# Cross-attention on eight cores: smaller first loads, an overflow guard from maxima, an fp32r residual, and another order of the context products

**Trace summary.** One profiled execution on the slowest core, in us unless ns is written; L12 is line 12 of the kernel. 1 busy time (PEld: TensorE's weight loads), 2 busy tenths in 40 slices (PEclk: granted clock), 3 DMA queues, 4 the chain that ended last, 5 costly groups with the idle time before them and its releaser, 6 DMA issues.

```text
span 68.6 us, 1199 instructions; the slowest of 8 cores (67.5 to 68.6 us)
## 1 busy us (share of the span) xinstructions
PE 53.5 (78%) x384; PEld 24.5 (36%) x384; DVE 29.5 (43%) x78; ACT 36.4 (53%) x46; POOL 3.8 (6%) x11
## 2 busy tenths in 40 slices
PE   0999739988997698999999899898959999911000
PEld 0334127425343222535522212322419668800000
DVE  2000002069800550842488889883607028566000
ACT  2500040679779989985966996987950005040000
POOL 4400000000000000000000000000000006060000
PEclk9999999999999999999999999999999999999755
DMA  0797898100000000000000000000000000043000
GB/s 0 195 259 155 181 236 324 69 0 0 0 0 0 0 0 10 0 0 0 0 10 0 0 0 0 10 0 0 0 0 0 0 10 0 0 153 123 30 19 10
DMA packets 1721, 3.07 MB, mean 45 GB/s; under 512 B 176, under 2 KB 688, under 8 KB 1712
## 3 DMA queue, kind: packets, MB, share of 16 engines
q1 hardware_dynamic: 1712, 2.96, 16.1%
HBM read 2.43 MB, written 0.52 MB: 43 GB/s over the span
## 4 chain that ended last, share of the span: by engine, by line
PE 53%; ACT 14%; DMA 11%; issue 8%; POOL 1%; DVE 1%; SPq 1%; ACTq 0%; DVEq 0%; POOLq 0%
PE scores L276 18%; PE pv L293 16%; ACT probs L450 12%; DMA inputs<-packed 11%; PE scores L319 5%; PE pv L255 3%; PE scores L326 2%; PE scores L321 2%; PE scores L228 2%; PE pv L221 2%; PE pv L305 1%; POOL rstd L701 1%; PE pv L228 1%; SPq L193 1%; ACT k_rows L441 1%
## 5 line engine op out<-in xcount | busy, mean ns | idle before, releaser
L450 ACT ACTIVATE probs<-scores 128x1024 f32<-128x1024 f32 x32 | 31.0, 1024 | 6.2 <-PE scores L276 5.9
L293 PE MATMUL pv<-probs,v_ones 128*32 128x512 f32 (+1 forms) x160 | 16.2, 514 | 0.8 <-ACT probs L450 0.8
L276 PE MATMUL scores<-q_high,k_parts 32*128 32x512 f32 x48 | 6.1, 492 | 1.4 <-ACT probs L450 1.4
L293 PEld LDWEIGHTS pv<-probs,v_ones 128*32 128x32 f32 x160 | 4.0, 108 | 7.4 <-issue 6.4
L424 ACT ACTIVATE squares<-scores 128x257 f32<-128x257 f32 x4 | 1.5, 386 | 8.4 <-PE scores L326 8.4
L276 PEld LDWEIGHTS scores<-q_high,k_parts 32*128 32x128 f32 x48 | 2.4, 181 | 9.9 <-issue 9.9
L331 PE MATMUL pv<-warm 128*128 128x512 bf16 x10 | 4.4, 626 | 1.9 <-DVE warm L648 1.9
L558 DVE STREAM_TRANSPOSE turned<-pv 128x512 f32<-128x512 f32 (+1 forms) x5 | 3.0, 606 | 5.5 <-PE pv L293 5.5
L701 POOL TENSOR_TENSOR rstd<-var,minus_half 128x1 f32<-128x1 f32 x4 | 2.1, 548 | 57.0 <-ACT squares L424 57.0
L276 PE MATMUL scores<-q_rows,k_rows 16*128 16x512 f32 x32 | 4.6, 637 | 0.6 <-ACT probs L450 0.6
L276 PE MATMUL scores<-q_low,k_parts 16*128 16x512 f32 x48 | 5.0, 393 | 0.0
(11 more groups left out here) (61 smaller groups left out, 53.2 us busy)
## 6 DMA issues: line engine op xcount, KB each, us to landing
inputs<-packed SPq DMA_DIRECT2D x4, 256.0 KB, 7.9
inputs<-packed SPq DMA_DIRECT2D x1, 390.0 KB, 3.7
inputs<-packed SPq DMA_DIRECT2D x1, 384.0 KB, 6.1
inputs<-packed SPq DMA_DIRECT2D x1, 320.0 KB, 8.7
vectors<-vectors_in SPq DMA_DIRECT2D x1, 256.0 KB, 6.4
out<-result SPq DMA_DIRECT2D x1, 256.0 KB, 2.3
out<-result SPq DMA_DIRECT2D x2, 128.0 KB, 1.9
```

Of the source, the lines that this page charges most:

```text
L276: last = nc.tensor.matmul(score_bank(n, j), keys[:, kt * P:(kt + 1) * P], queries, start=i == 0, stop=i == terms - 1)
L293: last = nc.tensor.matmul(context_bank(g, q0, q1)[LANES * j:LANES * (j + 1)], v_ones[:, kt, GROUP * g + j, :], probs[:, n % PROBS, j, q0:q ...
L450: nc.scalar.activation(probs[:, n % PROBS, 2 * part:2 * part + 2, :], scores[:, s % SLOTS], ACT.Exp, scale=SCORE_SCALE).then_inc(probs_rea ...
```

**Old kernel.**

| what | value |
|---|---|
| time, median of 3 runs | 70.87 us (70.75 to 70.97) |
| time of the profiled execution | 71.41 us |
| its span (slowest core; all cores 67.5 to 68.6) | 68.6 us |
| busy: PE, ACT, DVE, POOL | 53.5, 36.4, 29.5, 3.8 us |
| starts of the score products of steps 0, 4, 5, 9, 15 | 11.81, 21.39, 23.91, 34.15, 47.83 us |
| ACT: 32 exps of 128x1024 | 1024 ns each, 31.0 us in all |
| ACT: k_rows, q_rows bias of 128x512 | 0.69 us each |
| PE: projection of 128x256 in fp32, both parts | 1.03 to 1.13 us |
| PE: four half attends of four heads each | 1.86 to 1.93 us for two sets |
| DVE, 128x512: transpose, fp32r subtraction, cast | 0.71, 0.69, 0.43 us |
| DVE, 128x256: fp32 or fp32r tensor_scalar, scalar_tensor_tensor | 0.35, 0.48 us |
| DVE: x_biased, 128x512 tensor_scalar | 0.48 us each |
| DVE: bn_stats, bn_aggr | 0.42, 0.16 us each |
| last output product, start and end | 59.26, 60.29 us |
| guard's last instruction | starts 63.54 us |

**Reference program.**

```python
# x: (8, 512, 256), ctx: (8, 512, 256), 16 heads of 16
Q = (x @ Wq.T + bq)            # split into heads; K and V likewise from ctx
scores = einsum('bhqd,bhkd->bhqk', Q, K) / sqrt(16)
context = einsum('bhqk,bhkd->bhqd', softmax(scores), V)
y = context @ W_o.T + b_o + x
return (y - mean(y)) / sqrt(var(y) + 1e-5) * ln_gamma + ln_beta
```

**Patch.** The first loads carry half of the queries each (x_0 and x_1 are now the two halves of the 512 queries, each with both parts of the contraction), the second block's query weights come with the first load, and the query projections are made by halves ahead of the first scores. V takes its bias where it is copied from PSUM. The guard is taken from the largest absolute values of k_rows and q_rows: a product of maxima, summed per head on TensorE after step 12, and compared on VectorE. In steps 7 to 15 one attend follows each score product; attends 10 and 11 follow the loop, and then those of group 3, by query halves. The exp of the last step is split by query halves instead of by head pairs. The residual x plus bias is split into fp32r parts, so that its product with the centring matrix is four fp32r products a tile instead of two fp32 ones; all four tiles' first products stand ahead of all last ones. The fallback and its buffers are changed too; they do not run here.

```diff
-WARM_UP = 10
+WARM_UP = 6
...
-PIECES = (("w_q0", D), ("columns", 12), ("x_0", S), ("x_1", S), ("w_k0", D), ("ctx_0", S), ("ctx_1", S),
-          ("w_v", C * D), ("w_k1", D), ("w_q1", D), ("w_o", C * D), ("ident", P))
-LOADS = (("w_q0", "x_0"), ("x_1", "w_k0"), ("ctx_0", "ctx_0"), ("ctx_1", "ctx_1"), ("w_v", "w_v"), ("w_k1", "w_q1"),
-         ("w_o", "ident"))
-VECTORS = ("gamma", "beta")
+PIECES = (("w_q0", D), ("w_q1", D), ("columns", 8), ("x_0", S), ("w_k0", D), ("ctx_0", S), ("x_1", S), ("ctx_1", S),
+          ("w_v", C * D), ("w_k1", D), ("w_o", C * D), ("ident", P), ("head_sum", HEADS // BLOCKS))
+LOADS = (("w_q0", "x_0"), ("w_k0", "ctx_0"), ("x_1", "x_1"), ("ctx_1", "ctx_1"), ("w_v", "w_k1"), ("w_o", "head_sum"))
...
-        q0_bank, k0_first_bank, k0_second_bank = scores[:, 2, 0, :], scores[:, 2, 1, 0:HALF], pv[:, 1, 0:HALF]
-        block1_bank = pv[:, 1, :]
+        q0_banks = scores[:, 2, 0, 0:HALF], scores[:, 2, 1, 0:HALF]
+        k0_banks = pv[:, 1, 0:HALF], pv[:, 1, HALF:S]
+        q1_bank, k1_bank = pv[:, 0, :], pv[:, 1, :]
...
+            def load(first, last):
                 sp.dma_start(inputs[:, columns(first, last)], packed[:, columns(first, last)]).then_inc(loaded[first], 16)
-            sp.dma_start(vectors[:], vectors_in.partition_broadcast(P)).then_inc(vectors_loaded, 16)
+            for first, last in LOADS[:5]:
+                load(first, last)
+            sp.dma_start(vectors[:, 0:1], vectors_in[0:1].partition_broadcast(P)).then_inc(v_bias_loaded, 16)
+            for first, last in LOADS[5:]:
+                load(first, last)
+            sp.dma_start(vectors[:, 1:], vectors_in[1:].partition_broadcast(P)).then_inc(vectors_loaded, 16)
...
+            def project(bank, w, source, half, done=None):
                 for c in range(C):
-                    last = nc.tensor.matmul(bank, qk_w[n][:, c], cT[half][:, c], start=c == 0, stop=c == C - 1)
-                return last
+                    last = nc.tensor.matmul(bank, w[:, c], source[half][:, c], start=c == 0, stop=c == C - 1)
+                if done is not None:
+                    last.then_inc(done, 1)
+            def project_q0(half):
+                pe.wait_ge(x_loaded[half], 16)
+                project(q0_banks[half], qk_w[Q0], xT, half, q_projected[half])
             def project_k0(half):
-                if half == 0:
-                    pe.wait_ge(w_loaded[K0], 16)
                 pe.wait_ge(ctx_loaded[half], 16)
-                project_keys((k0_first_bank, k0_second_bank)[half], K0, half).then_inc(k_projected[half], 1)
-            def project_k1(half):
-                if half == 0:
-                    pe.wait_ge(w_loaded[K1], 16)
-                    pe.wait_ge(k_biased[K0_SECOND], 1)
-                last = project_keys(block1_bank[:, half * HALF:(half + 1) * HALF], K1, half)
                 if half:
-                    last.then_inc(k_projected[K1_WHOLE], 1)
+                    pe.wait_ge(k_biased[FIRST], 1)
+                project(k0_banks[half], qk_w[K0], cT, half, k_projected[half])
+            def project_q1(half):
+                pe.wait_ge(x_loaded[half], 16)
+                project(q1_bank[:, half * HALF:(half + 1) * HALF], qk_w[Q1], xT, half, q_projected[WHOLE] if half else None)
+            def project_k1():
+                pe.wait_ge(w_loaded[K1], 16)
+                pe.wait_ge(k_biased[SECOND], 1)
+                for half in range(2):
+                    project(k1_bank[:, half * HALF:(half + 1) * HALF], qk_w[K1], cT, half, k_projected[WHOLE] if half else None)
             def project_v(t):
                 bank = pv[:, t // 2, t % 2 * D:(t % 2 + 1) * D]
                 if t == 0:
                     pe.wait_ge(v_w_loaded, 16)
+                    pe.wait_ge(q_biased[WHOLE], 1)
...
-                pe.wait_ge(probs_ready, 2 * n + 2)
+                pe.wait_ge(probs_ready, 2 * n + 1 + half if n == STEPS - 1 else 2 * n + 2)
                 if g == 0:
                     pe.wait_ge(v_ready, max(kt + 1, 2))
                 elif n == T:
-                    pe.wait_ge(bias_summed, 1)
+                    pe.wait_ge(v_ready, T)
+                elif n == 2 * T:
+                    pe.wait_ge(bound_found, 1)
...
+            def find_bound():
+                pe.wait_ge(product_ready, 1)
                 pe.wait_ge(o_w_loaded, 16)
-                pe.wait_ge(v_ready, T)
-                for m in range(C):
-                    for c in range(C):
-                        last = nc.tensor.matmul(block1_bank[:, m:m + 1], o_w[:, c, m * P:(m + 1) * P], v_bias[:, c:c + 1],
-                                                start=c == 0, stop=c == C - 1)
-                last.then_inc(bias_multiplied, 1)
-            def sum_sound():
-                pe.wait_ge(sound_found, 1)
-                pe.wait_ge(power_ready, 1)
-                nc.tensor.matmul(pv[0:1, 0, 0:1], sound_rows[:], minus_half[:], start=True, stop=True).then_inc(
-                    sound_summed, 1)
+                pe.wait_ge(pv_copied, 1)
+                for b in range(BLOCKS):
+                    last = nc.tensor.matmul(pv[0:1, 0, b * 8:(b + 1) * 8], peak_product[:, b:b + 1], head_sum,
+                                            start=True, stop=True)
+                last.then_inc(bound_summed, 1)
...
-                    nc.tensor.matmul(y_bank[t], x_biased[:, c, rows], centre[:, c], start=c == 0, stop=False)
+                    for part in (x_high, x_low):
+                        nc.tensor.matmul(y_bank[t], part[:, t // 2, c, in_half], centre[:, c],
+                                         start=c == 0 and part is x_high, stop=False)
...
-            project_q(0)
+            project_q0(0)
+            project_q1(0)
             project_k0(0)
+            project_q0(1)
+            project_q1(1)
+            score(0)
             project_k0(1)
-            score(0)
+            score(1)
             project_v(0)
-            score(1)
+            score(2)
             project_v(1)
-            score(2)
-            project_k1(0)
             score(3)
-            project_k1(1)
+            project_k1()
             score(4)
-            project_q(1, (0,))
+            attend(0)
             score(5)
-            project_q(1, (1,))
+            project_v(2)
             score(6)
-            attend(0)
-            project_v(2)
-            score(7)
-            attend(1)
             project_v(3)
-            done = 2
-            for n in range(8, STEPS):
+            for n in range(7, STEPS):
                 score(n)
-                if n == 8:
-                    multiply_bias()
-                for _ in range(2 if n % 2 else 1):
-                    if done < STEPS - T:
-                        attend(done)
-                        done += 1
-            for kt in range(T):
-                attend(STEPS - T + kt, 0)
-            pe.wait_ge(x_ready, 1)
+                attend(n - 6)
+                if n == 12:
+                    find_bound()
+            attend(10)
+            attend(11)
+            for half in range(2):
+                for n in range(STEPS - T, STEPS):
+                    attend(n, half)
+            pe.wait_ge(x_split, 1)
             pe.wait_ge(centre_ready, 1)
             pe.wait_ge(context_low, 1)
             pe.wait_ge(o_w_split, 1)
-            output_first(0, 0)
-            output_first(0, 1)
-            for kt in range(T):
-                attend(STEPS - T + kt, 1)
-            output_last(0, 0)
-            output_last(0, 1)
-            output_first(0, 2)
-            output_first(0, 3)
-            output_last(0, 2)
-            output_last(0, 3)
-            sum_sound()
+            for t in range(T):
+                output_first(0, t)
+            for t in range(T):
+                output_last(0, t)
...
+            for half in range(2):
+                act.wait_ge(q_projected[half], 1)
+                nc.scalar.activation(q_rows[:, 0, half * HALF:(half + 1) * HALF], q0_banks[half], ACT.Identity,
+                                     bias=qk_bias[:, Q0:Q0 + 1]).then_inc(q_biased[half], 1)
             for s in range(2 * STEPS):
                 n, part = divmod(s, 2)
-                if s == 8:
-                    act.wait_ge(k_projected[K1_WHOLE], 1)
-                    nc.scalar.activation(k_rows[:, 1], block1_bank, ACT.Identity,
-                                         bias=qk_bias[:, K1:K1 + 1]).then_inc(k_biased[K1_WHOLE], 1)
-                elif s == 12:
-                    act.wait_ge(q_projected[1], 1)
-                    nc.scalar.activation(q_rows[:, 1], block1_bank, ACT.Identity,
-                                         bias=qk_bias[:, Q1:Q1 + 1]).then_inc(q_biased[1], 1)
-                act.wait_ge(scores_ready, s + 1)
+                if s == 0:
+                    act.wait_ge(q_projected[WHOLE], 1)
+                    nc.scalar.activation(q_rows[:, 1], q1_bank, ACT.Identity,
```

(150 more changed lines are left out.)

133 lines of the change are left out of this document (58 added, 75 removed).

**Outcome.** The kernel now needs 3.2% less time.

The changed kernel took 68.76 us (68.23 to 69.60, 4 runs) beside 70.88 us (70.75 to 70.97) for the kernel before: ratio 0.968, interval 0.960 to 0.975. The median is of all four executions, while the ratios in this document leave out executions in a slower state, here the one of 69.60 us.

A forecast was written before the change was run, and what follows sets the result against it. Prediction: loading, TensorE in turn with ScalarE's exponentials, and VectorE behind them set the end. 70.87 + 0.7 (loading) + 0 (loop and after) - 1.4 (end) = 70.2, plus 0.1 for warm-up: 70.3 us, range 68.8 to 72.0.

The forecast's parts named there:

- The forecast's 1.4 us for the end: End of the kernel: with the guard known early, flag reads and ending follow the last result directly; -1.4 us.
- the 4.9 us behind the flag: End of the kernel before: flag reads and ending that followed the guard's being known at 63.68 us; 4.9 us.
- The forecast's +0.7 us for loading: Before the first scores: waiting for x's second half, about 126 KB further, then two 1.0 us projections; about +0.7 us.
- fewer warm-up products 0.1 us: Start of the kernel: an allowance for fewer warm-up products, 0.1 us added to the sum.
- Loop and what follows it: First score to last output product: loop gains and the work past it add up to about 0, 48 us as before.
- Both halves of the second key projection in one step: In the loop: both halves now stand in one step, costing +0.4 us.
- Past the loop: From step 15's scores to the last output product: leftover attends, cheaper residual product and TensorE's stall, +3.1 us.
- The stall on VectorE: Past the loop: TensorE waits about 2.3 us while VectorE does 3.3 us of other work before emptying group 2's bank.
- the residual's product: Past the loop: from 0.86 us a tile in fp32 to four fp32r products at 0.12 us each; -1.5 us for four tiles.
- The leftover attends: Past the loop: attends left over from the loop, worth about 2.3 us more.
- its way to slower: Past the loop: VectorE's queue is 1 us longer than reckoned, idle TensorE returns at its lower clock; gives 72.2 us.
- the forecast had set this at zero: From the end of the last output product to the last result: no change, 0 us.

**Why the forecast had the side right and the size wrong.**

**The main cause: the flag is known early, and TensorE's branch on it no longer ends the program.** In the kernel before, the flag was known at 63.68 us, 1.45 us after the last result, and all engines branched on it then. The branch took 45 ns on ScalarE, but 3.4 us on TensorE, and VectorE went on 3.8 us after its own; the span ended at 68.6 us, 6.4 us after the last result. In the changed kernel TensorE's branch starts at 59.3 us beside the last products, and the span ends 3.5 us after the last result. Two runs show what this is worth. The kernel before, with the guard left out and its flag set at the start, took 68.14 us against 70.60 (ratio 0.964, 0.958 to 0.971), as much as the whole change gains (0.968); about 0.7 of these 2.5 us lie outside the spans, as told at the end of this part. The changed kernel, with nothing but the guard's last comparison moved behind the last result, took 69.94 us against 68.76 (ratio to the kernel before 0.990 against 0.968): TensorE's branch, then from 64.5 us on, reached the barrier last, at 68.1 us. That run puts back the late branch and not the guard's own 1.45 us, so it gives the smaller number, 1.2 us by the medians and 1.6 us by the ratios.

**The forecast's 1.4 us for the end was mis-sized; 2.9 us was measured in the span, and 2.5 us in the time of the run that changed only this.** It took the 4.9 us behind the flag for a fixed piece that follows whatever comes last. The cost belongs to engines: TensorE's share starts when TensorE's own work and the flag are there, and once the flag is early it lies beside the layer norm. The stores take the end instead, as with the early flag alone the last one had landed only at 65.9 us, 3.8 us after the last result. The Trainium skill, page "Runtime: NRT & Kernel Launch", section "Instruction fetch mechanics", says that a taken branch to a target outside the window already fetched has to fetch it by DMA before execution goes on; the trace agrees in that only on TensorE and VectorE do some 3 to 4 us pass from a branch to the next instruction, but no run here shows that they are this fetch.

**The forecast's +0.7 us for loading was mis-sized: +3.35 us on the slowest core.** It took the change's first loads for 126 KB more ahead of the first scores and for two projections at full pace, gave fewer warm-up products 0.1 us, and a later start of TensorE behind a larger first load nothing. The first load, which had grown from 390 to 516 KB, let TensorE begin at 5.1 to 5.5 us on cores 0, 2, 5 and 6, but at 7.1 to 7.8 us on cores 1, 3, 4 and 7: one core of every pair is late. Six warm-up products end at 4.6 us, so TensorE stood idle for up to 3.2 us, and from the first to the thirteenth matmul it took 4.4 to 5.3 us on the late cores, against 2.7 us at full pace. On core 3 the granted clock was 0.66 and 0.71 in these stretches, on the way between the two levels of 1.2 and 2.4 GHz; on core 7 the clock's row shows 1.00 while the matmuls run at half pace, so there the durations have to be read. The pause alone does not explain the slow pace. Behind six warm-up products the first four projection matmuls took 1.4 to 2.05 us on 22 of 24 cores in three profiled kernels, on one of them after a pause of only 0.16 us, and 1.10 us on the other two; behind ten they took 1.03 to 1.25 us on 14 of 16 cores in two kernels, though the pauses went up to 1.66 us. With the first load at 388 KB and ten warm-up products every core began by 6.10 us at full pace, the latest first scores came at 12.49 us instead of 15.16, and the kernel took 67.07 us (ratio to the kernel before 0.952). The late start thus takes 1.1 to 1.7 us away from the change, by the ratios and by the medians. How much is the size's and how much the warm-up's is open: with ten warm-up products alone, a core that began as late as 7.80 us and kept full pace had its first scores at 12.31 us, and one that began at 7.16 us and fell to half pace at 13.40. The Trainium skill's "HBM Reference", section "Specifications (TRN2)", says that the two cores of a pair share one memory's bandwidth; the trace's early and late core in each pair fits that, but no run here gave a core the memory alone.

**Loop and what follows it were forecast to cancel; from the first scores to the last output product the kernel gained 2.14 us.** The loop gained 3.85 us: steps 5 to 9 went from 10.2 to 8.0 us, and steps 9 to 15 from 13.7 to 12.0 us, with one attend (a step's product with V) in each. The gain of steps 5 to 9 is in three steps that took 2.80, 2.73 and 2.70 us: two held an attend and a V projection, the third an attend and the bias product. With the second query projection moved ahead and the bias product gone, each step holds one such piece. The step that had held half of the query projection took about 2.0 us even before. Both halves of the second key projection in one step cost nothing: the first five steps took 12.10 us before and 12.17 after (+0.4 was forecast). Past the loop +3.1 us was forecast and 1.71 measured. The stall on VectorE was foreseen and is there, 1.83 us instead of 2.3, and the residual's product fell from 0.86 to 0.48 us a tile as forecast. The leftover attends were priced at 2.3 us and cost 1.6: from the last step's scores to the end of the first query half's attends it took 5.18 us instead of 3.60, a stretch in which TensorE had waited 0.78 us for the last exp before.

**One attend a step is no gain by itself.** Done alone in the kernel before, it brought the last step's scores 1.55 us forward and still made the kernel slower, 71.20 against 70.60 us (ratio 1.007), since the attends past the loop delay the third group's context and all that VectorE does behind it. That gains made in the loop come back past it was the forecast's step that held here. In the change the gain of steps 5 to 9 came from the moved projection and the removed bias product and did not come back; no run did these alone.

**The stall that was foreseen could not be had back by order.** With the third group's context ahead of the residual's split on VectorE the kernel took 71.11 instead of 68.76 us: the idle time moved ahead of the output products, grew to 2.77 us, and these then ran at a granted clock of 0.54. The forecast had named this as its way to slower; in the change itself it did not happen, as the output products followed attends without a pause.

The last result came 0.59 us later behind the last output product, since four tiles come in one row where the first two were done long before; the forecast had set this at zero.

**That the forecast came within 1.5 us of the time is in part luck.** It priced the start 2.65 us and the last results 0.6 us too low, the loop and what follows it 2.2 us and the end 1.5 us too high, and these nearly cancel: the span changed by 1.1 us where 0.6 was forecast.

One thing stays open. A part of the gain lies outside the spans, where the trace shows nothing. In 20 executions of the kernel before, the time was 1.9 to 2.9 us more than the longest span, 2.4 on average; in those of the changed kernel it was 1.5 to 1.6 us more, with the late flag 1.5, with the small first load 1.5 to 1.6, and with the early flag alone 1.7 to 1.8. The longest span fell from 68.2 us to 67.0 with the change and to 66.35 with the early flag alone. So of some 2.1 us gained by the change about 0.9, and of the 2.5 us of the early flag about 0.7, are not accounted for by the branches or by anything else in the trace. The forecast had no term for this.

**What to carry to other kernels.**

A flag that all engines branch on belongs where each engine can read it while others still work: price such a branch from the sequencer's lines, engine by engine, and not as a tail behind whatever comes last. A larger first load should be judged on the latest core of each pair and together with the warm-up that has to last until it lands. Time taken out of a loop counts only when the chain behind the loop does not wait for the work that was put off.

**What the runs showed of the hardware.**

- A branch on a flag took 45 ns on ScalarE, GpSimd and the stores' queue, but 3.3 to 3.9 us on TensorE, on every core of every kernel here, and VectorE's next instruction came 2.7 to 3.8 us after its own branch. On VectorE this scatters from core to core: 2.9 to 3.8 us in one execution of the kernel before, with TensorE's branch at the same time on every core; where TensorE's branch lay earlier, 2.9 to 3.4 us with the early flag alone and up to 3.6 us with the small first load.
- TensorE's branch started at 55.1 to 59.3 us in the changed kernel, while its last products were still running, so its 3.4 to 3.9 us cost nothing there.
- The same first load of 516 KB lets TensorE begin at 5.1 to 5.5 us on one core of a pair and at 7.1 to 7.8 us on the other, in all four pairs; the spans of the cores, before within 1.1 us, then lie 4.2 us apart.
- After six warm-up products a pause of 0.62 us was followed by matmuls at full pace on one core (1.10 us for four) and by half pace on another (2.05 us, in the kernel with the late flag), and one of 0.16 us by half pace too; after ten, 1.66 us was followed by full pace and 0.85 us by half pace. What a pause of under two microseconds costs is no fixed number.
